# Dots first, one reciprocal for pivot and norm, and the reflector as weight in a tridiagonalisation of a 120 x 120 matrix

### What is the reference?

```
degv = A.sum(axis=0) + A.sum(axis=1) - jnp.diagonal(A)
dinv = degv ** (-0.5)
Ln = dinv[:, None] * (jnp.diag(degv) - A) * dinv[None, :]   # A is adj, 120 x 120
_, U = jnp.linalg.eigh(Ln)
agg = jnp.einsum('vn,bvd->bnd', U, features)                # features: relu(layernorm(x))
h = jax.nn.relu(agg @ W1 + b1)
out = h @ W2 + b2
...                                                         # attention over out, batch norm: z
return jnp.einsum('nv,bvd->bnd', U, z) + z
```

### What was edited?

The step's arithmetic is put in another form. On TensorE, the dots come ahead of the product with A, and take the reflector, the column and A's own column; the dot with the correction is gone, since a second vector (`M2`) and `U_HAT`, side by side in `refl`, give the whole correction in one tensor_tensor_reduce. One reciprocal on two columns gives the inverse of the pivot and of the norm. ScalarE no longer copies the column, and forms `P1` from the projected vector at the end of the step; its root always stands ahead of the first outer product. The next column is the reflector times a factor less `P1`. The diagonal's half is taken by a TensorE product of its own. GpSimd forms `mcol`, and subtracts instead of adds. The split of the steps at `SMALL` is gone, and so are `rowpick`, `cweight` and their constants.

```diff
...
-                zcol, dots, proj, corner = bank[0][0:n, 0:1], bank[1][0:n, 0:5], bank[2][0:n, 0:3], bank[6][0:r, c:n]
-                am, ulast, mlast = refl[0:r, FREE_A, c:n], refl[0:n, U_HAT, c:n], mcol[0:n, :]
-                sign, inv_s, signed_half_s, norm_guess, dcol, am_inv_s, inv_u1, q, p1, v_inv_s, c1, v1, vcol = (
-                    reflect_cols[0:n, i:i + 1] for i in (HALF_SIGN, INV_S, SIGNED_HALF_S, NORM_GUESS, DCOL, FREE_A_INV_S, INV_U1, Q,
-                                                         P1, V_INV_S, C1, V1, V_COL))
-                pre, half_gap = pair_scratch[0:n, :], cweight[0:r, 3:4]
+                dots, pairs, s_ = bank[1][0:n, 0:3], bank[1][0:n, 3:5], bank[1][0:n, 1:2]
+                zcol, proj, half_diagonal = bank[0][0:n, 0:1], bank[2][0:n, 0:2], bank[3][0:r, 0:1]
+                (sign, inv_s, signed_half_s, inv_root, root, dcol, inv_u1, inv_norm, p1, uv_s, vcol, half_gap, gap_part,
+                 change) = (reflect_cols[0:n, i:i + 1] for i in range(CHANGE + 1))
+                pre, am = pair_scratch[0:n, :], refl[0:r, COLUMN_A, n - 1:n]
 
                 dve.wait_ge(dots_done, k + 1)
-                dve.reciprocal(inv_s, dots[:, 0:1]).then_inc(inv_s_ready, 1)
-                step(dve.tensor_scalar(sign, dots[:, 1:2], 0.0, 0.5, ALU.is_ge, ALU.subtract))
+                dve.reciprocal(inv_s, s_).then_inc(inv_s_ready, 1)
+                step(dve.tensor_scalar(sign, pairs[:, 0:1], 0.0, 0.5, ALU.is_ge, ALU.subtract))
                 signed = here()
                 if k:
-
-                    dve.wait_ge(nm_ready, k)
-                    step(ttr(scratch[0:n, 0:5], dots, cweight[0:n, :], c1))
-                    dve.wait_ge(z_done, k + 1)
-                    step(stt(v1, mlast, dots[:, 3:4], zcol, ALU.mult, ALU.add))
-                    corrected = here()
-                else:
-                    dve.wait_ge(z_done, k + 1)
-                    dve.tensor_copy(vcol, zcol).then_inc(v_ready, 1)
-
+                    dve.wait_ge(dve_steps, mark['second', k - 1])
+                step(ttr(scratch[0:n, 0:3], refl[0:n, M2:U_HAT + 1, n - 1], dots, change))
+                changed = here()
                 dve.wait_ge(dve_steps, signed)
-                step(dve.tensor_tensor(signed_half_s, dots[:, 0:1], sign, op=ALU.mult))
+                step(dve.tensor_tensor(signed_half_s, s_, sign, op=ALU.mult))
                 scaled = here()
 
-                if k >= SMALL:
-                    dve.wait_ge(inv_norm_ready, k + 1)
-                    step(dve.reciprocal(norm_guess, inv_norm[0:n, :]))
-                if k:
-
-                    dve.wait_ge(dve_steps, corrected)
-                    stt(vcol, ulast, c1, v1, ALU.mult, ALU.add).then_inc(v_ready, 1)
-
-                if k < SMALL:
-                    dve.wait_ge(inv_norm_ready, k + 1)
-                    step(dve.reciprocal(norm_guess, inv_norm[0:n, :]))
+                dve.wait_ge(root_ready, k + 1)
+                step(dve.reciprocal(root, inv_root))
+                dve.wait_ge(z_done, k + 1)
+                dve.wait_ge(dve_steps, changed)
+                dve.tensor_tensor(vcol, change, zcol, op=ALU.add).then_inc(v_ready, 1)
                 dve.wait_ge(dve_steps, scaled)
-                step(stt(pre, inv_norm[0:n, 0:1].broadcast_to([n, 2]), signed_half_s, dots[:, 1:3], ALU.mult, ALU.add))
-                rooted = here()
-
-                dve.wait_ge(v_ready, k + 1)
-                step(dve.tensor_tensor(v_inv_s, vcol, inv_s, op=ALU.mult))
-
-                dve.wait_ge(am_ready, k + 1)
-                step(dve.tensor_tensor(am_inv_s[0:r], am, inv_s[0:r], op=ALU.mult))
-
-                dve.wait_ge(dve_steps, rooted)
-                step(stt(u1_norm[0:n, k, :], norm_guess.broadcast_to([n, 2]), sign, pre, ALU.mult, ALU.add))
+                step(stt(pre, inv_root.broadcast_to([n, 2]), signed_half_s, pairs, ALU.mult, ALU.add))
                 dve.wait_ge(dve_steps, here())
-                step(dve.reciprocal(inv_u1, u1_norm[0:n, k, 0:1]))
-                inverted = here()
-                step(stt(p1[0:r], v_inv_s[0:r], u1_norm[0:r, k, 1:2], deltaI[0:r, r - 1:r], ALU.mult, ALU.add))
-
-                dve.wait_ge(dve_steps, inverted)
-                if k < SMALL:
-                    dve.tensor_tensor(refl[0:r, U_HAT, r - 1:r], am, inv_u1[0:r], op=ALU.mult).then_inc(u_ready, 1)
+                step(stt(u1_norm[0:n, k, :], root.broadcast_to([n, 2]), sign, pre, ALU.mult, ALU.add))
+                dve.wait_ge(dve_steps, here())
+                dve.reciprocal(reflect_cols[0:n, INV_U1:INV_NORM + 1], u1_norm[0:n, k, :]).then_inc(inv_u1_ready, 1)
 
                 dve.wait_ge(proj_done, k + 1)
-                step(ttr(pair_scratch[0:r, :], proj[0:r, 0:3:2], reflect_cols[0:r, INV_U1:ONE + 1], q[0:r]))
-                projected = here()
-                if k >= SMALL:
-                    dve.tensor_tensor(refl[0:r, U_HAT, r - 1:r], am, inv_u1[0:r], op=ALU.mult).then_inc(u_ready, 1)
-
-                dve.wait_ge(acol_ready, k + 1)
-                step(dve.tensor_tensor(Db[0:n, k + 1:k + 2], proj[:, 1:2], inv_s, op=ALU.mult))
-
-                dve.wait_ge(dve_steps, projected)
-                stt(refl[0:r, COLUMN_A, r - 1:r], am_inv_s[0:r], q[0:r], p1[0:r], ALU.mult, ALU.subtract).then_inc(a_ready, 1)
-
+                dve.wait_ge(inv_s_ready, k + 1)
+                step(dve.tensor_tensor(Db[0:n, k + 1:k + 2], proj[:, 0:1], inv_s, op=ALU.mult))
+                measured = here()
+                dve.wait_ge(inv_u1_ready, k + 1)
+                dve.tensor_tensor(refl[0:r, U_BESIDE:U_HAT + 1, r - 1], am.broadcast_to([r, 2]), inv_u1[0:r].broadcast_to([r, 2]),
+                                  op=ALU.mult).then_inc(u_ready, 1)
+                dve.wait_ge(dve_steps, measured)
+                step(stt(uv_s, inv_norm, proj[:, 1:2], Db[0:n, k + 1:k + 2], ALU.mult, ALU.add))
+                dve.wait_ge(p1_ready, k + 1)
+                dve.wait_ge(u_ready, k + 1)
+                dve.wait_ge(dve_steps, here())
+                stt(refl[0:r, COLUMN_A, r - 1:r], refl[0:r, U_HAT, r - 1:r], uv_s[0:r], p1[0:r], ALU.mult, ALU.subtract).then_inc(a_ready, 1)
+
+                dve.wait_ge(old_diagonal_done, k + 1)
+                step(stt(half_gap[0:r], Db[0:r, k + 1:k + 2], 0.5, half_diagonal, ALU.mult, ALU.add))
+                halved = here()
                 dve.wait_ge(a_ready, k + 2)
-                step(dve.tensor_tensor(dcol[0:r], refl[0:r, COLUMN_A, r - 1:r], refl[0:r, A_COLUMN, r - 1:r], op=ALU.subtract))
-
-                dve.wait_ge(urow_done, k + 1)
-                step(stt(half_gap, Db[0:r, k + 1:k + 2], -0.5, corner, ALU.mult, ALU.add))
+                step(dve.tensor_tensor(dcol[0:r], refl[0:r, COLUMN_A, r - 1:r], refl[0:r, A_COLUMN, r - 1:r], op=ALU.add))
+                dve.wait_ge(dve_steps, halved)
+                step(dve.tensor_tensor(gap_part[0:r], refl[0:r, U_HAT, r - 1:r], half_gap[0:r], op=ALU.mult))
+                mark['parts', k] = here()
                 dve.wait_ge(dve_steps, here())
-                stt(mcol[0:r, :], refl[0:r, U_HAT, r - 1:r], half_gap, dcol[0:r], ALU.mult, ALU.add).then_inc(nm_ready, 1)
+                step(stt(refl[0:r, M2, r - 1:r], gap_part[0:r], -2.0, dcol[0:r], ALU.mult, ALU.add))
+                mark['second', k] = here()
 
...
             for k in range(STEPS + 1):
                 n = N - 1 - k
                 if k:
+                    pool.wait_ge(dve_steps, mark['parts', k - 1])
+                    pool.tensor_tensor(out=mcol[0:n, :], in0=reflect_cols[0:n, GAP_PART:GAP_PART + 1],
+                                       in1=reflect_cols[0:n, DCOL:DCOL + 1], op=ALU.subtract).then_inc(nm_ready, 1)
                     pool.wait_ge(urow_outer_ready, k)
-                    pool.tensor_tensor(out=A1[0:n, 0:n], in0=urow_outer[0:n, 0:n], in1=A[0:n, 0:n], op=ALU.add).then_inc(A1_ready, 1)
+                    pool.tensor_tensor(out=A1[0:n, 0:n], in0=A[0:n, 0:n], in1=urow_outer[0:n, 0:n], op=ALU.subtract).then_inc(A1_ready, 1)
                     pool.wait_ge(mrow_outer_ready, k)
                     pool.wait_ge(A1_ready, k)
-                if k < STEPS:
-                    old, change = (A1, mrow_outer[0:n, n - 1:n]) if k else (A, refl[0:n, ZERO, n - 1:n])
-                    newest = refl[0:n, A_COLUMN, n - 2:n - 1]
-                    pool.tensor_tensor(out=newest, in0=old[0:n, n - 1:n], in1=change, op=ALU.add).then_inc(acol_ready, 1)
-                    pool.wait_ge(acol_ready, k + 1)
-                    pool.tensor_tensor(out=rowpick[0:n, n - 1:n], in0=newest, in1=hident[0:n, n - 1:n], op=ALU.mult).then_inc(corner_ready, 1)
-                if k:
-                    pool.tensor_tensor(out=A[0:n, 0:n], in0=mrow_outer[0:n, 0:n], in1=A1[0:n, 0:n], op=ALU.add).then_inc(A_ready, 1)
+                    if k < STEPS:
```

(79 more changed lines are left out.)

1 line of the change is left out of this document (removed).

### What does the profiler show before the change?

How to read it: one execution, slowest core, us unless ns; L and a number is a source line. 1 busy time by engine, 2 the same in 40 slices (tenths; PEclk the granted TensorE clock), 3 DMA queues, 4 the chain that set the end, 5 groups by cost and what they waited for, 6 DMA issues and landing times.

```text
span 675.3 us, 11583 instructions; the slowest of 8 cores (672.1 to 675.3 us)
## 1 busy us (share of the span) xinstructions
PE 420.6 (62%) x2454; PEld 342.0 (51%) x2454; DVE 574.7 (85%) x4039; ACT 278.1 (41%) x942; POOL 216.9 (32%) x715
## 2 busy tenths in 40 slices
PE   1777767666665544443327677363025899999993
PEld 1666555555444433322117666252013688888872
DVE  2888888888888899999999898999983788999982
ACT  1333333333333333333338665022000568777773
POOL 6333333333333333333333521001000124444443
PEclk9999999999999999999999657555555999999997
DMA  5900000000000000000000000000000000111112
GB/s 102 199 2 0 1 1 1 0 2 1 1 0 2 1 2 2 0 1 3 0 1 0 1 2 0 0 1 1 0 0 1 0 2 16 30 30 30 31 36 68
DMA packets 7109, 9.75 MB, mean 14 GB/s; under 512 B 2317, under 2 KB 2949, under 8 KB 7039
## 3 DMA queue, kind: packets, MB, share of 16 engines
q1 hardware_dynamic: 7039, 9.01, 5.9%
HBM read 5.07 MB, written 3.93 MB: 13 GB/s over the span
## 4 chain that ended last, share of the span: by engine, by line
DVE 59%; PE 28%; issue 6%; POOL 4%; ACT 3%; POOLq 0%; DVEq 0%; ACTq 0%
PE bank L1212 14%; DVE reflect_cols L383 8%; DVE inv_pivots L575 7%; DVE Qt L579 5%; PE bank L1217 4%; PE bank L1218 3%; PE bank L1219 3%; DVE u_norm L383 2%; DVE mcol L383 2%; DVE reflect_cols L442 2%; DVE pair_scratch L383 2%; DVE piv L660 2%; DVE inv_piv L656 2%; DVE reflect_cols L476 2%; DVE cweight L383 2%
## 5 line engine op out<-in xcount | busy, mean ns | idle before, releaser
L1212 PE MATMUL bank<-rowpick,refl 119*118 119x119 f32 (+58 forms) x236 | 50.7, 311 | 81.9 <-DVE refl L496 53.3
L969 POOL TENSOR_TENSOR A<-urow_outer,A 118x118 f32<-118x118 f32 (+58 forms) x118 | 36.8, 312 | 179.3 <-ACT urow_outer L1045 179.3
L1055 ACT ACTIVATE refl<-refl 118x1 f32<-118x1 f32 (+58 forms) x118 | 23.9, 203 | 147.5 <-DVE refl L383 147.5
L1212 PEld LDWEIGHTS bank<-rowpick,refl 119*118 119x118 f32 (+58 forms) x236 | 32.5, 189 | 88.9 <-POOL rowpick L977 88.2
L1212 PE MATMUL bank<-refl,reflect_cols 119*119 119x3 f32 (+58 forms) x236 | 43.0, 251 | 34.5 <-DVE reflect_cols L383 34.1
L1212 PE MATMUL bank<-ident,mcol 118*118 118x118 f32 (+58 forms) x236 | 53.5, 322 | 13.9 <-DVE mcol L383 11.1
L575 DVE RECIPROCAL inv_pivots<-Qt 120x14 f32<-120x14 f32 x354 | 60.6, 213 | 0.3
L1212 PEld LDWEIGHTS bank<-refl,reflect_cols 119*119 119x119 f32 (+58 forms) x236 | 32.6, 193 | 55.8 <-DVE reflect_cols L383 55.3
L579 DVE TENSOR_TENSOR Qt<-Dl,inv_pivots 120x14 f32<-120x14 f32 x354 | 48.9, 174 | 0.0
L1045 ACT ACTIVATE urow_outer<-bank,mcol 118x118 f32<-118x118 f32 (+58 forms) x118 | 35.0, 297 | 30.2 <-DVE mcol L383 30.2
L1212 PEld LDWEIGHTS bank<-ident,mcol 118*118 118x118 f32 (+58 forms) x236 | 32.2, 190 | 23.3 <-DVE mcol L383 20.0
(11 more groups left out here) (426 smaller groups left out, 1493.2 us busy)
## 6 DMA issues: line engine op xcount, KB each, us to landing
x_all<-in_x_dram SPq DMA_DIRECT2D x4, 960.0 KB, 17.2
out_dram<-o SPq DMA_DIRECT2D x16, 240.0 KB, 2.4
w_s<-in_L_gnn_W_dram SPq DMA_DIRECT2D x2, 256.0 KB
b_s<-in_L_gnn_b_dram SPq DMA_DIRECT2D x1, 240.0 KB
wo_s<-in_L_gnn_wo_w_dram SPq DMA_DIRECT2D x1, 60.0 KB
gwb<-in_L_gnn_g_w_dram SPq DMA_DIRECT2D x1, 60.0 KB
phb<-in_L_gnn_ph_w_dram SPq DMA_DIRECT2D x1, 60.0 KB
thb<-in_L_gnn_th_w_dram SPq DMA_DIRECT2D x1, 60.0 KB
```

Of the source, the lines that this page charges most:

```text
L969: pool.tensor_tensor(out=A1[0:n, 0:n], in0=urow_outer[0:n, 0:n], in1=A[0:n, 0:n], op=ALU.add).then_inc(A1_ready, 1)
L1055: act.activation(refl[0:n - 1, FREE_A, n - 1:n], refl[0:n - 1, COLUMN_A, n - 1:n], ACT.Copy).then_inc(am_ready, 1)
L1212: return te.matmul(dst, lhsT, rhs, start=True, stop=True)
```

### How long did it take before?

| | |
|---|---|
| median of 3 runs | 677.01 us (675.35 to 677.08) |
| profiled execution | 677.02 us, its span 675.3 us (cores 672.1 to 675.3 us) |
| busy, share of the span | VectorE 85%, TensorE 62%, ScalarE 41%, GpSimd 32% |
| chain of waits, by engine | VectorE 59%, TensorE 28%, issue 6%, GpSimd 4%, ScalarE 3% |
| granted TensorE clock, 14 to 340 us | 1.00 |
| in the step with n = 76, one instruction | reciprocal 0.16 us, tensor_tensor 0.14 to 0.15 us, fused scalar_tensor_tensor 0.15 to 0.21 us (one 0.33 us), ScalarE root 0.20 us, GpSimd on one column 0.19 to 0.21 us |
| the same step, matrix sized | TensorE row product 0.54 us, projection 0.42 us; ScalarE outer product 0.32 us; GpSimd add 0.34 to 0.38 us |

### What happened to the run time?

Faster: a run takes 3.4% less time than it did.

The changed kernel takes 653.30 us (median of 4 runs, 652.97 to 653.63) against 676.86 us before: a ratio of 0.9657, with a 95% interval from 0.9640 to 0.9673. That is 23.6 us off; 651 us was forecast, with 639 to 666 us as the range.

A forecast was written before the change was run, and what follows sets the result against it. The 118 successive reflector steps, each a loop of VectorE and TensorE, were taken as the bound. Savings of 10 us, 12 us and 4 us took 26 us off 677 us, to 651 us, range 639 to 666 us.

The forecast's parts named there:

- The dots leave sooner: TensorE: dots go ahead of the matrix product, 0.24 us off at n = 76, 0.05 us at n = 17.
- VectorE's chain becomes shorter: VectorE, reciprocal to next column: about 1.85 us, 0.27 us under 2.12 us; nothing won at small n.
- nine lengths: VectorE's new chain: 0.16, root 0.20, 0.15, 0.19, 0.21, 0.16, reflector 0.15, weight 0.20, column 0.21 us.
- The projection ends last above n = 100 and leaves 0.1 us of the gain: At n above 100 the projection, queued behind the row product, ends last, leaving some 0.1 us of VectorE's gain.
- No new wait for the matrix update: GpSimd's vector and ScalarE's later outer product delay the update, but the product needs it later too: no new wait.
- The sum: Reflector steps: 27 save 0.38 us, 35 save 0.35 us, 41 save 0.1 us, the rest nothing: 26 us off.
- The way to a slower kernel: Row product holds projection back 0.4 us in 60 large steps; 58 small lose 0.1 us: about 684 us; slower 0.07.

### Why the time was right, and which steps of the prediction were not

The main cause of the gain is the order on TensorE: the dots go ahead of the product with A. Put alone into the kernel before, the order took it from 677 to 658.9 us (18.1 us off); taken back in the changed kernel, it cost 22.4 of the 23.2 us that the ratio gives, and left 675.9 us.

**The dots leave sooner (forecast: 0.24 us off a step at n = 76, 0.05 us at n = 17).** Right in kind, and too small. The way from the finished column to the next reciprocal, TensorE's part of the step, fell from 0.82 to 0.50 us at n = 76, by 0.41 us a step above n = 102, and still by 0.14 us from n = 17 down. The order alone gave at most 0.40 us a step, and nothing from n = 51 down; some 5 of its 18 us came by another way, as two of VectorE's operations no longer fell on GpSimd's adds (0.33 and 0.30 us at n = 76 became 0.21 and 0.15 us). The rest came because VectorE's reciprocal had stood in its queue behind the small operations of the update, of which one waited for the reflector's product on TensorE (0.20 us at n = 74, once the dots were ahead). In the changed kernel that wait is gone, and the last of these operations starts 0.29 us after the column instead of 0.55 us (n = 76) and 0.38 us (n = 17). The prediction had not counted this as a term; it is read from the traces, and no run changed it alone.

**VectorE's chain becomes shorter (forecast: from 2.12 to 1.85 us at n = 76, no change at small n).** This is the step that failed. VectorE's part, from the first reciprocal to the end of the next column, went to 2.02 us at n = 76; it grew from 2.14 to 2.27 us above n = 102, from 1.87 to 2.00 us at n = 35 to 51 and from 1.74 to 1.95 us below n = 18. With the order put back, all of the new arithmetic and its new places were worth 0.8 us.

The sum was also wrong as written. Its nine lengths add to 1.63 us, and with eight hand-overs of 0.05 us to 2.03 us, not 1.85 us: by its own terms only 0.09 us were to be won at n = 76. That 2.02 us was measured is chance, since some operations overlap (the weight starts 0.09 us after the reflector, which takes 0.16 us) and three other things were missed.

- The sum gave the reflector's weight, the factor that it gets in the next column, 0.20 us. In nearly all steps above n = 60 it runs while GpSimd adds to A, and ends with that add: 0.44 us at n = 112 (to 38.48, the add to 38.47) and 0.30 us at n = 76 (to 135.88, the add to 135.87). With GpSimd's adds cut to one column it took 0.22 us at n = 112, and the kernel 4.3 us less. The kernel before had such rows as well: its reflector took 0.30 us at n = 76, ending with an add, where 0.15 us was summed. The Trainium skill, page "SBUF — State Buffer", section "Who interferes with whom", states that a VectorE instruction with two inputs in SBUF contends with a GpSimd instruction that reads SBUF, and that the second to start is blocked until the first is through. The ends that coincide agree with that, and the weight has two inputs in SBUF. Which of the two starts second can't always be told from the records: at n = 76 the weight starts 0.05 us behind the add, at n = 112 it starts 0.01 us ahead of it.
- The hand-over from the weight to the column was summed at some 0.05 us. It is 0.12 to 0.14 us in 81 of the steps of the changed kernel (n = 30 and more), and in the others `P1` holds the column longer. No run shows why.
- `P1`, the projected vector times the inverse norm plus a small diagonal, was not in the chain that was summed. On ScalarE it takes 0.386 us and can start only when the pair of inverses is there, so at n = 17 VectorE stands idle for 0.19 us until it ends. With its bias operand dropped it took 0.294 us, and the kernel with the adds cut to one column 4.5 us less. It is still better on ScalarE: on VectorE it cost 13.9 us.

**The projection ends last above n = 100 and leaves 0.1 us of the gain (forecast).** It did not end last: at n = 112 it ends at 37.80, before the pair of inverses (37.91). No gain was left all the same, since VectorE's operation ahead of that pair is lengthened by GpSimd's first add too (0.32 us at n = 112, 0.22 us with the adds cut to one column).

**No new wait for the matrix update (forecast).** This held for the update itself. The chain of waits of the changed kernel runs through the update on ScalarE, GpSimd and TensorE, but without TensorE's product for the half of the diagonal, which stands in that ring, the time was 652.7 us and can't be told from 653.3 us. The new wait that did come, for `P1`, was on another path.

**The sum.** Forecast and measured gain by stretch of n: 10 and 8.5 us (118 to 92), 12 and 11.9 us (92 to 57), 4 and 3.7 us (57 to 16), nothing and 1.0 us lost (the last 14). The total is near because errors were opposite: TensorE's part gave more than was summed, VectorE's part nothing. And the sum did not use its own parts: at n = 76 they were 0.24 and 0.27 us, 0.51 us in all, but it took 0.35 us for these steps and gave no reason. The measured step there is 0.42 us shorter, 0.32 us by TensorE's part and 0.10 us by VectorE's. That the stretches agree so closely is luck.

**The way to a slower kernel** (the projection held back by 0.4 us behind the row product) did not come: at n = 76 the projection starts 0.06 us after its vector is written (134.94 after 134.88). Forecast with it were 0.1 us lost in each of the 58 small steps; measured was a loss of 0.07 us in the last 14 alone.

### What carries over to other kernels?

- In a step that goes round between two engines, first ask which instruction of each queue the other engine waits for, and put it first. Moving one 0.2 to 0.4 us product behind another was worth 18 us of 677 in the kernel before; rewriting the arithmetic around it was worth 1 us without that and 5 us with it.
- In a chain of small dependent operations, sum every path that meets at the last one, those over other engines too, and look up what other engines do at that moment: the length of an instruction in an old trace can hold for its old place alone. A row that is twice as long as others of its kind is worth asking about: here it ended with an add on GpSimd.
- When two rings end nearly together, the chain of waits names one; only a run without its suspected link tells whether it binds.

### What did the runs show of the hardware?

- VectorE and GpSimd: a fused VectorE operation on a single column takes 0.21 to 0.22 us alone, but 0.30 us at n = 76 and 0.44 us at n = 112 when GpSimd's matrix add runs at the time. In the reflector steps of the changed kernel all 115 two-input operations so lengthened (fused ones of 0.25 us or more, others of 0.20 us or more) end within 0.04 us of the end of a GpSimd operation, so the stall goes by what is left of GpSimd's add, not by the operation's own size.
- ScalarE on one column: 0.203 us for the root (immediate scale), 0.294 us with the scale from SBUF, 0.386 us with scale and bias from SBUF. The Trainium skill, page "ScalarE: Activation LUTs", section "What ACT_TABLE_LOAD costs", gives 186 ns plus 0.833 ns per element and about 93 ns more for each such operand; an estimate from these is 187, 280 and 373 ns. The steps between the three agree (91 and 92 ns here); each measured time is 13 to 16 ns longer.
- VectorE's queue: independent one-column operations of 0.14 to 0.16 us start 0.05 to 0.09 us apart (134.22, 134.31, 134.36 at n = 76), so by estimate one more of them costs about half of its length. One that waits holds up all that stand behind it.
- A dependent operation on VectorE mostly starts 0.03 to 0.05 us after the end of the one that it needs; the next column starts 0.12 to 0.14 us after the weight. What makes the difference is open.
